# Attention loop with fewer lags and other engines for its vector work, and constant bf16 products in TensorE's waits

### What does this kernel compute?

```python
# x, ctx: (8, 256, 256) f32; 8 heads of 32; 8 experts, 2 of them for each token, 512 slots each
x = x + mlstm(layernorm(x), ctx, ctx)          # q = layernorm(x); k = v = ctx
x = x + moe(layernorm(x))

# mlstm, for each batch and head
ig, fg = [q, k, v] @ igate_w.T + igate_b, [q, k, v] @ fgate_w.T + fgate_b
cs = cumsum(log_sigmoid(fg))
log_D = where(lower_triangle, cs[:, None] - cs[None, :], -inf) + ig[None, :]
m = max(log_D, -1)
C = (q @ k.T) / sqrt(32) * exp(log_D - m)
h = C / (maximum(abs(sum(C, -1)), exp(-m)) + 1e-6) @ v
h = (h - mean(h)) / sqrt(var(h) + 1e-5) * ln_scale    # over the 256 of all heads

# moe
top2 of x @ Wr + br; gates = softmax(top2)
slots of an expert: its tokens in order, at most 512, the rest dropped
final[token] += gate * (gelu(xg @ W1 + b1) @ W2 + b2)
```

### Which lines change?

The loop has 21 steps, and the lags are shorter (row turned at 4, router at 5, ranks and scatter at 6). The scores' queries are laid out in two copies instead of four, masked by a per-partition factor, and each score product takes 64 partitions instead of 128. `h*ln_scale + x` goes from GpSimd to VectorE as two fused operations, the router's normed row from VectorE to ScalarE, one of two copies of the turned sums from VectorE to ScalarE. The turned rows go to `ps_r` instead of `ps_t`. The splits of the first expert's weights move ahead of the loop (three of eight low parts stay in it). GELU's table is loaded after the loop by hand. `keep_clock(n)` puts n products of 128x512 bf16 constants, whose result nothing reads, into TensorE's queue: 24 in the gate chain and ahead of the first unit, 2 in each of 16 units, 10 or 14 in each of the last 5 steps, 40 between loop and FFN.

```diff
-        q_diag = sb("q_diag", [P, 2, KC, HPC, P], F32, first)
...
-        STEPS = UNITS + 8
...
+        def place(h):
+
+            k, j = divmod(h, HPC)
+            return ((j // 2) * 4 + k * 2 + j % 2) * P
...
+            def scatter(b, halves):
+                pool.wait_ge(placed, b + 1)
+                if b == 0:
+                    pool.wait_ge(pads_out, 16)
+                for i in halves:
+                    for k in range(2):
+                        c = 2 * i + k
+                        nc.gpsimd.indirect_dma_start(
+                            slots, bass.IndirectOffsetOnAxis(ap=slot_i[:, b % 2, c:c + 1], axis=0),
+                            row[:, b % ROWS, i, :], None, bounds_check=E * CAP - 1, oob_is_err=False,
+                        ).then_inc(rows_out[b % 2], 16)
+
...
-            for step in range(STEPS + 1):
+            for step in range(STEPS):
...
+                if (b := batch_at(step, 3)) is not None:
+                    pool.wait_ge(x1_stats, b + 1)
+                    if b >= 1:
+                        pool.wait_ge(row_ready, b)
+                    link(nc.gpsimd.tensor_scalar(rs_1[:, :], mv_1[:, :, 1], LN_EPS, None, ALU.add))
+                    link(nc.gpsimd.tensor_tensor(rs_1[:, :], rs_1[:, :], eps_half[:, 0:2], ALU.pow))
+                    for i in range(2):
+                        last = nc.gpsimd.tensor_scalar(nb_1[:, i:i + 1], mv_1[:, i, 0:1], rs_1[:, i:i + 1], -1.0, ALU.mult, ALU.mult)
+                    last.then_inc(x1_rstd, 1)
+                if step == UNITS + 1:
+                    scatter(5, [1])
+                if (b := batch_at(step, 6)) is not None:
+                    scatter(b, [0])
...
-                if (b := batch_at(step, 3)) is not None:
-                    hh = h_sb[:, b % 2, :, :]
-                    pool.wait_ge(h_normed, b + 1)
-                    link(nc.gpsimd.tensor_tensor(hh, hh, lns[:, :].unsqueeze(1).broadcast_to([P, 2, D]), ALU.mult))
-                    x1 = x_all[:, 2 * b:2 * b + 2, :]
-                    nc.gpsimd.tensor_tensor(x1, hh, x1, ALU.add).then_inc(x1_ready, 1)
...
-                b = batch_at(step, 9) if step < UNITS + 1 else batch_at(step, 10)
-                if b is not None:
...
-                            ).then_inc(rows_out[b % 2], 16)
+                if (b := batch_at(step, 6)) is not None and b != 5:
+                    scatter(b, [1])
...
-                for j in range(HPC):
-                    last = nc.scalar.activation(q_diag[DH * j:DH * (j + 1), u % 2, :, j, :],
-                                                xcT[DH * j:DH * (j + 1), u, 0:KC, :], ACT.Copy)
-                    last.then_inc(q_ready, 1)
+                for a in range(2):
+                    last = nc.scalar.activation(q_diag[:, u % 2, :, a, :], xcT[:, u, 0:KC, :], ACT.Identity,
+                                                scale=q_side[:, a:a + 1])
+                last.then_inc(q_ready, 1)
...
+            def first_high(pieces):
+                for j in pieces:
+                    act.wait_ge(w_in[j], 16)
+                    nc.scalar.activation(w_hi[0][:, j, :], w_raw[:, j, :], ACT.Copy).then_inc(w_hi_ready, 1)
...
+            first_high(range(3))
...
+            first_high(range(3, 5))
...
+            first_high(range(5, PIECES))
...
+            for step in range(STEPS):
...
-                if (b := batch_at(step, 7)) is not None:
+                if (b := batch_at(step, 6)) is not None and b <= 5:
+                    pair_exp(b)
+                if (b := batch_at(step, 5)) is not None:
                     act.wait_ge(row_turned, b + 1)
                     if b >= 1:
                         act.wait_ge(router_done, b)
-                    nc.scalar.activation(rowT[:, :, :], ps_t.rearrange("p (k s) -> p k s", k=KC), ACT.Copy).then_inc(rowT_ready, 1)
+                    nc.scalar.activation(rowT[:, :, :], ps_r.rearrange("p (k s) -> p k s", k=KC), ACT.Copy).then_inc(rowT_ready, 1)
+                if 2 <= step + 1 < UNITS:
+                    diag_queries(step + 1)
...
-                if (b := batch_at(step, 8)) is not None:
-                    act.wait_ge(picked, b + 1)
-                    nc.scalar.activation(gexp[:, b % 2, :], gdiff[:, b % 2, :], ACT.Exp).then_inc(gexp_ready, 1)
-                if 0 <= (j := step - 1) < PIECES:
-                    act.wait_ge(w_in[j], 16)
-                    nc.scalar.activation(w_hi[0][:, j, :], w_raw[:, j, :], ACT.Copy).then_inc(w_hi_ready, 1)
...
+                if (b := batch_at(step, 1)) is not None:
+                    act.wait_ge(o_done, 2 * b + 1)
...
+                    nc.scalar.activation(o_sb[:, 0, :].rearrange("p (h n) -> p h n", h=NH), turned_sums, ACT.Copy
...
+                if (b := batch_at(step, 3)) is not None:
...
+                    for i in range(2):
+                        last = nc.scalar.activation(row[:, b % ROWS, i, 0:D], x_all[:, 2 * b + i, :], ACT.Identity,
+                                                    bias=nb_1[:, i:i + 1], scale=rs_1[:, i:i + 1])
+                    last.then_inc(row_ready, 1)
+                if (b := batch_at(step, 5)) is not None and b >= 6:
+                    pair_exp(b)
+            nc.scalar.preload_act_table_set("gelu_and_others")
...
+            for j in range(HPC):
+                for a in range(2):
+                    last = nc.vector.memset(q_side[DH * j:DH * (j + 1), a:a + 1], SCALE if j % 2 == a else 0.0)
...
+            def first_low(pieces):
+                for j in pieces:
+                    dve.wait_ge(w_hi_ready, j + 1)
+                    nc.vector.tensor_tensor(w_lo[0][:, j, :], w_raw[:, j, :], w_hi[0][:, j, :].bitcast(F32), ALU.subtract
+                                            ).then_inc(w_lo_ready, 1)
...
+            first_low(range(2))
...
+            first_low(range(2, 5))
...
+            def slots_of(b):
+                dve.wait_ge(ranked, b + 1)
...
+            def routing(b):
+                dve.wait_ge(router_done, b + 1)
...
+            def heads_joined(b):
...
+                dve.wait_ge(f_done, b + 1)
...
+                dve.wait_ge(o_done, 2 * b + 2)
+                nc.vector.tensor_tensor(o_sb[:, 1, :].rearrange("p (h n) -> p h n", h=NH), turned_sums,
+                                        f_sb[:, :].rearrange("p (h n) -> p h n", h=NH), ALU.add).then_inc(o_taken[1], 1)
...
+                for i in range(2):
+                    last = nc.vector.scalar_tensor_tensor(out=hh[:, i, :], in0=hh[:, i, :], scalar=mv_h[:, i, 0:1],
+                                                          in1=lns[:, :], op0=ALU.subtract, op1=ALU.mult)
+                link(last)
+
+            def x1_of(b):
+
+                dve.wait_ge(h_rstd, b + 1)
+                for i in range(2):
+                    x1 = x_all[:, 2 * b + i, :]
+                    last = nc.vector.scalar_tensor_tensor(out=x1, in0=h_sb[:, b % 2, i, :], scalar=rs_h[:, i:i + 1], in1=x1,
+                                                          op0=ALU.mult, op1=ALU.add)
+                last.then_inc(x1_ready, 1)
+                dve.wait_ge(x1_ready, b + 1)
+                for i in range(2):
...
+            for step in range(STEPS):
...
-                    b, i = divmod(u, 2)
-                    dve.wait_ge(o_done, u + 1)
-                    sums = ps_t.rearrange("p (h n) -> p h n", h=NH)[:, :, 0:DV]
-                    if i == 0:
-                        nc.vector.tensor_copy(o_sb[:, 0, :].rearrange("p (h n) -> p h n", h=NH), sums).then_inc(o_taken, 1)
-                    else:
...
+                if (b := batch_at(step, 6)) is not None:
+                    slots_of(b)
                 if (b := batch_at(step, 2)) is not None:
...
+                    heads_joined(b)
                 if (b := batch_at(step, 3)) is not None:
-                    hh = h_sb[:, b % 2, :, :]
-                    dve.wait_ge(h_rstd, b + 1)
-                    for i in range(2):
-                        last = nc.vector.tensor_scalar(hh[:, i, :], hh[:, i, :], mv_h[:, i, 0:1], rs_h[:, i:i + 1],
-                                                       ALU.subtract, ALU.mult)
-                    last.then_inc(h_normed, 1)
-                if (b := batch_at(step, 4)) is not None:
-                    dve.wait_ge(x1_ready, b + 1)
-                    for i in range(2):
-                        last = nc.vector.bn_stats(stat_1[:, i, :], x_all[:, 2 * b + i, :])
-                    link(last)
-                    for i in range(2):
-                        last = nc.vector.bn_aggr(mv_1[:, i, :], stat_1[:, i, :])
-                    last.then_inc(x1_stats, 1)
+                    x1_of(b)
                 if (b := batch_at(step, 5)) is not None:
-                    dve.wait_ge(x1_rstd, b + 1)
-                    if b >= ROWS:
-                        dve.wait_ge(rows_out[(b - ROWS) % 2], 64 * ((b - ROWS) // 2 + 1))
-                    for i in range(2):
```

(191 more changed lines are left out.)

145 lines of the change are left out of this document (26 added, 119 removed).

### What did one profiled run look like?

How to read it: one execution, slowest core, us unless ns; L and a number is a source line. 1 busy time by engine, 2 the same in 40 slices (tenths; PEclk the granted TensorE clock), 3 DMA queues, 4 the chain that set the end, 5 groups by cost and what they waited for, 6 DMA issues and landing times.

```text
span 398.2 us, 6255 instructions
## 1 busy us (share of the span) xinstructions
PE 322.0 (81%) x2097; PEld 259.2 (65%) x2097; DVE 243.9 (61%) x648; ACT 199.9 (50%) x381; POOL 217.1 (55%) x273
## 2 busy tenths in 40 slices
PE   0798398988889883330599999999999999999970
PEld 0665264555646562220389999899999999998870
DVE  7641436789999997760157655676665666666410
ACT  1354258766575530000266666566666566665700
POOL 5260601445456684577056258486575947665670
PEclk9997579999999995555589999999999999999995
DMA  6930290000021212441744455346444553100120
GB/s 200 356 101 2 95 339 16 28 26 28 1 81 41 69 54 78 142 157 45 227 142 121 158 147 173 116 136 191 134 159 122 173 165 101 48 20 2 46 68 13
DMA packets 34248, 43.00 MB, mean 108 GB/s; under 512 B 4354, under 2 KB 27600, under 8 KB 34088
## 3 DMA queue, kind: packets, MB, share of 16 engines
q1 hardware_dynamic: 28648, 32.84, 27.0%
q0 software_dynamic: 4608, 9.53, 7.2%
q10 hardware_dynamic: 960, 0.23, 0.3%
HBM read 30.71 MB, written 14.81 MB: 114 GB/s over the span
## 4 chain that ended last, share of the span: by engine, by line
PE 61%; issue 9%; ACT 8%; DVE 8%; POOL 6%; DMA 5%; SPq 1%; POOLq 0%; ACTq 0%; DVEq 0%
PE ps_s L1058 23%; PE ps_a L1075 10%; PE ps_f L1075 5%; PE ps_o L1075 5%; POOL slots L431 4%; ACT q_diag L493 4%; DMA x_all<-in_x_dram 3%; PE ps_s L892 2%; PE ps_x L969 2%; DVE row L732 2%; PE ps_x L1037 2%; PE ps_a L1089 1%; ACT oT_sb L541 1%; PE ps_a L942 1%; PE ps_a L945 1%
## 5 line engine op out<-in xcount | busy, mean ns | idle before, releaser
L827 DVE TENSOR_TENSOR w_lo<-w_raw,w_hi 128x512 fp32r<-128x512 f32 x56 | 43.1, 769 | 59.3 <-ACT w_hi L578 59.3
L572 ACT ACTIVATE g_f<-ps_s,b_cols 128x512 f32<-128x512 f32 x64 | 44.1, 689 | 62.5 <-PE ps_s L1058 62.3
L457 POOL DMA_INDIRECT acc<-out_dram,token x32 | 36.2, 1132 | 32.0 <-DMA out_dram<-res,token 21.6
L1058 PE MATMUL ps_s<-x_hi,w_hi 128*128 128x512 f32 x128 | 52.3, 409 | 0.7 <-DVE x_lo L791 0.7
L834 DVE TENSOR_TENSOR g_lo<-g_f,g_hi 128x512 fp32r<-128x512 f32 x64 | 49.2, 768 | 5.2 <-ACT g_hi L582 5.2
L1058 PE MATMUL ps_s<-x_hi,w_lo 128*128 128x512 f32 x128 | 51.4, 402 | 0.0
L1058 PE MATMUL ps_s<-x_lo,w_hi 128*128 128x512 f32 x128 | 51.4, 402 | 0.0
L467 POOL DMA_INDIRECT out_dram<-res,token x32 | 33.7, 1053 | 31.4 <-DVE res L818 24.3
L431 POOL DMA_INDIRECT slots<-row,slot_i x32 | 31.9, 998 | 21.3 <-DVE row L778 13.2
L582 ACT ACTIVATE g_hi<-g_f 128x512 fp32r<-128x512 f32 x64 | 39.8, 622 | 0.3
L578 ACT ACTIVATE w_hi<-w_raw 128x512 fp32r<-128x512 f32 x56 | 34.8, 621 | 0.0
(11 more groups left out here) (214 smaller groups left out, 785.8 us busy)
## 6 DMA issues: line engine op xcount, KB each, us to landing
w_raw<-in_L_ffn_W_dram SPq DMA_DIRECT2D x64, 256.0 KB, 3.0
slots<-pad_row SPq DMA_DIRECT2D x1, 4160.0 KB, 14.9
xg<-slots SPq DMA_DIRECT2D x7, 520.0 KB, 3.9
x_all<-in_x_dram SPq DMA_DIRECT2D x4, 512.0 KB, 9.4
c_all<-in_ctx_dram SPq DMA_DIRECT2D x4, 512.0 KB, 9.7
out_dram<-x_all SPq DMA_DIRECT2D x8, 256.0 KB, 2.1
b_b<-in_L_ffn_b_dram SPq DMA_DIRECT2D x1, 1024.0 KB, 6.9
xg<-slots SPq DMA_DIRECT2D x4, 130.0 KB, 2.2
```

Source lines behind the costliest of these rows:

```text
L457: nc.gpsimd.indirect_dma_start(acc[:, t, :], None, out_rows, bass.IndirectOffsetOnAxis(ap=token[:, e % 3, t:t + 1], axis=0), bounds_check= ...
L572: nc.scalar.activation(g_f[:, g % 3, :], ps_s[:, (g % 2) * CAP:(g % 2 + 1) * CAP], ACT.Gelu, bias=b1_cols[:, g:g + 1]).then_inc(gelu_done, 1)
L827: nc.vector.tensor_tensor(w_lo[(e + 1) % 2][:, j, :], w_raw[:, j, :], w_hi[(e + 1) % 2][:, j, :].bitcast(F32), ALU.subtract).then_inc(w_lo ...
L1058: last = mm(bank, a, b[:, s, k, :], start=(n == 0), stop=(n == 3 * KC - 1))
```

### How long did it take before?

| | |
|---|---|
| time, median of 3 (lowest, highest) | 400.72 us (399.52 to 401.26) |
| the profiled execution: its time, its span | 399.98 us, 398.2 us |
| busy share: PE, DVE, ACT, POOL | 81%, 61%, 50%, 55% |
| granted TensorE clock, mean | 0.9 of full speed |
| first and last start of the product `cmat`, and its mean | 51.6 us, 144.6 us, 1222 ns |
| scatter `slots` on POOL, L431, and its mean | x32, 998 ns |
| last scatter's transfer ends, FFN's first product starts | 190.1 us, 196.25 us |

### What was expected?

Four stretches were taken to matter, with VectorE and TensorE bounding the loop and TensorE the unchanged FFN. Savings of 2 + 3 + 12 + 14 + 3 = 34 us gave 367 us, between 354 and 382, faster at 0.96.

### What happened to the run time?

Change in run time: +3.9%.

The changed kernel takes 416.58 us in the median of four runs (413.26 to 418.77) beside 400.67 us before (399.52 to 401.26): a ratio of 1.0394, 95% interval 1.0315 to 1.0472. It is slower by 4%. The profiled execution took 413.26 us with a span of 411.5 us, 13.3 us over the one of before; it was the fastest of the four.

A forecast was written before the change was run, and what follows sets the result against it.

The forecast's parts named there:

- the loop: VectorE and TensorE, both busy most of its 85.1 us, get less work: 1.5 us for each of 8 batches, 12 us.
- strongest way to a slower end: In TensorE's queue, 154 constant products precede ready work; half unhidden cost 46 us, giving 413 us; slower at 0.02.
- Less work for the engines: In the loop, VectorE about 2 us less a batch; TensorE's scores about 0.9 us less a unit, constant products adding 0.61.
- Gate chain and first units: Ahead of the loop: first scores leave the gate chain, 2 us won; first three units at full clock, about 3 us.
- Behind the loop: One batch's chain after the last product: shorter lags and a router without detours leave about 31 of 45.5 us, 14 less.
- The FFN's start: Its 18 products take 7.13 us, most at the low clock; kept up, they and the turns save 3 us.

### Why was the prediction wrong?

The forecast was 367 us, faster by 34; the kernel took 416.6 us, slower by 16. The step that failed is the loop. It was put at 12 us less, on the ground that both VectorE and TensorE have less to do there; what their instructions wait for was not in the sum. It took 29.0 us more: 122.0 us from the first to the last product `cmat`, 93.0 before.

**The main cause is the order of waits in two engines' queues.** With the shorter lags the batch's row for the router, which ScalarE now norms, stands at the end of one step in ScalarE's queue, ahead of the next step's exponential, and its factors come from a chain through VectorE (residual, statistics) and GpSimd (power, two small products) that begins only behind that step's `cmat`. In one pair of steps ScalarE stood there for 4.33 us, with the exponential's input complete 2.3 us before the row even started. And VectorE's `f_sb`, which frees the bank for TensorE's next state product, went from ahead of `cmat` to behind `cmat` and the slots' ten small operations. Each lengthens a circle of waits through the engines: that pair lasted 18.9 us, and 12.4 us with both put right. With the row a step later, behind the exponential, the kernel took 398.4 us and its loop 107.5; with `f_sb` ahead of `cmat` as well, 379.0 us and 85.9 us for the loop, with every other part of the change kept. That is 36.1 us of the loop from the places of two operations. How it splits between them is open: with `f_sb` moved alone the kernel took 394.1 us once and 403.8 to 405.9 us three times. Even with both put right the loop is 7.1 us shorter than before, not the 12 of the forecast.

**The low clock is a consequence that adds to it.** TensorE idled 3.0 us for the turned sums and 1.1 us for `f_sb` in the pair, and the granted clock of the loop fell from 0.98 to 0.82; from the state product to the scores it then took 8.8 us, against 4.8 at full clock with the order mended. With 56 more constant products in the wait for the turned sums, and the order of the real work as changed, the loop's clock was 0.95, the loop 110.8 us and the time 404.6 us. By this some 11 of the 36 us are the clock's and the rest the waits', an estimate, since the clock stayed below 1.00 and the added products take time too.

**The constant products are not the main cause.** The forecast's strongest way to a slower end had them standing in TensorE's queue unhidden, at 413 us. The time came near that by another way: without all of them the kernel still took 410.6 us and its loop 121.9 us, as long as with them. They cost about 4 us behind the loop. With the two operations put right they change nothing that the intervals show, 379.0 us with them and 375.3 without, and the loop keeps a clock of 0.98 without them.

**Less work for the engines: right in kind, but it did not set the pace.** The scores on 64 partitions went from 1.98 to 1.13 us at full clock, as forecast (0.9 less). The Trainium skill, page "TensorEngine Tiling (Array Packing)", section "When to Use Tiling", names a contraction of 64 as a case for twofold row tiling; the trace agrees with 1.13 us where the full height took 1.98. VectorE's busy time between the first and the last `cmat` fell by only 3.6 us, to 72.84, where 2 us for each of 8 batches were forecast. With shorter lags more of the later parts falls between the two; up to the FFN's first product it fell by 12.1 us, or 1.5 us a batch. The fused operations took about 0.44 us each.

**Gate chain and first units: nearly right in the sum, not in its parts.** Two us were forecast from the gate chain and three from the first units at full clock. The first `cmat` starts 3.3 us earlier and the fourth 4.5 us, so the first units gave 1.2 us. The forecast had read their clock from a stretch that also holds the gate chain, 0.67; from the first to the fourth `cmat` it was 0.88 before (the first view) and 1.00 after (start:end, length, busy us of PE, PEld, DVE, ACT and POOL with instructions, PEclk, DMA share, GB/s):

```profile
51.57:67.85 16.28, 15.84 (x106) 9.21 (x106) 7.82 (x18) 11.43 (x26) 1.42 (x3) 0.88 0.58 179
```

```profile
48.30:63.35 15.05, 13.46 (x128) 9.10 (x129) 9.66 (x19) 9.05 (x21) 2.12 (x5) 1.00 0.69 214
```

**Behind the loop: right in kind, too large.** From the last `cmat` to the FFN's first product 51.7 us became 41.9, 9.8 less; the forecast had 14 for this chain. Without the constant products it is 37.7 us, 14.0 less. The sum had left out that TensorE comes to its real work only when the products queued before it are done. This is such a place in the changed kernel's timeline:

```profile
186.46 1.09 ACT L591 ACTIVATE row<-x_all,nb,rs 128x256 f32<-128x256 f32 x2 [4.61 <-POOL nb L437]
...
187.16 2.56 PE L903 MATMUL ps_s<-mask,identb 128*128 128x512 bf16 x6
...
189.94 1.23 PE L903 MATMUL ps_s<-mask,identb 128*128 128x512 bf16 x3 [0.22 <-issue]
191.01 0.60 PE L1079 MATMUL ps_x<-ident,row 128*128 128x128 f32 x4
191.44 3.19 PE L903 MATMUL ps_s<-mask,identb 128*128 128x512 bf16 x14
191.64 0.60 ACT L563 ACTIVATE rowT<-ps_x 128x512 f32<-128x512 f32 x1 [4.00 <-PE ps_x L1079]
...
194.46 0.95 PE L1060 MATMUL ps_x<-wr_sb,rowT 128*128 128x8 f32 x8
```

The row had been ready at 187.55 us and its turned copy at 192.24; TensorE came to them 3.5 and 2.2 us later.

**The FFN's start: right.** Its first 18 products take 4.41 us instead of 7.13, and the FFN 2.6 us less in all; 3 were forecast.

### What carries over to other kernels?

When lags in a software pipeline are shortened, busy times say nothing of the new pace: for each instruction with a wait, ask which chain across the engines ends it, and what stands behind it in the same queue that is already ready and that other engines wait for. Here an operation whose input came last in a step belonged behind the next step's exponential, and one that frees a bank belonged first. Constant products delay the real work behind them in the queue, and that comes off what they gain; before adding them, take away the wait that makes the engine idle, since here that brought the loop's clock from 0.82 to 1.00, and to 0.98 with no constant products at all.

### What did the runs show of the hardware?

A product of 128x512 bf16 took 0.43 us at the low clock (2.56 us for six) and 0.22 us back to back at full clock, as in this piece of the changed kernel's chain, so the same queue of them costs double where the clock has fallen:

```profile
191.61 3.02 PE ps_s L903 x14
```

The Trainium skill, page "TensorE: Matmul & The Clock Gate", section "Wait — 56ns, not 53.3ns?", gives 426.7 and 215.7 ns start to start; the trace agrees, with 2.56 us for six and 3.02 us for 14.

Two constant products in each unit did not hold the clock of a loop whose waits for TensorE were 3 us and 1 us a pair (0.82 with them, 0.77 without); eight more in the longer wait brought 0.95. The same real work with the same constant products thus ran at 0.82 and at 1.00, by nothing but the places of two operations in the queues of other engines.
